# A fused six-layer kernel on 8 cores: router operands in PSUM, gates two chunks ahead of the combine steps, downs four behind, the identity loaded through ScalarE's queue

## The chip, the cores and the metric

One Trainium2 chip, all 8 of its cores. Each core has its own TensorE (PE), VectorE (DVE), ScalarE (ACT), GpSimd (POOL) and SyncE (SP, which here only issues DMAs), its own SBUF and PSUM, and 16 DMA engines. The engines run their own instruction queues in order and meet only through semaphores. The metric is device time in microseconds of the slowest core.

## What is computed

Four sequences of 256 tokens with 256 features go through six residual layers. Two cores share a sequence: both compute all of it, and only the last attention and the last LoRA layer are split into halves of 128 tokens.

```
x = x + 0.5 * moe(layernorm(x))          # MoE 0
x = x + attention_rope(layernorm(x))
x = x + 0.5 * moe(layernorm(x))          # MoE 1, same weights
x = x + 0.5 * lora(layernorm(x))
x = x + attention_landmarks(layernorm(x))
x = x + 0.5 * lora(layernorm(x))

moe: scores = sigmoid(xt @ gate_w.T)                 # 16 experts in 4 groups
     keep the 2 groups with the largest maximum, of them the 4 largest scores
     combine[t, e] = the kept scores, divided by their sum
     g = silu(xt @ W1[e].T) * (xt @ W3[e].T) * combine[:, e]
     y = sum over e of g @ W2[e].T  +  silu(xt @ Ws1.T) * (xt @ Ws3.T) @ Ws2.T
```

Ties in both top-k choices go to the lower index.

## The kernel before

**MoE tiling.** The hidden dimension of the shared expert (352, padded to 384) and of the 16 experts (16 x 176) is laid out as CH = 25 chunks of 128; chunks 0 to SC-1 = 2 are the shared expert and need no combine weight. A chunk has 768 weight columns: up 1, up 3 and down (line 38, CW). All 256 tokens go through every chunk. fp32 is imitated with bf16 pairs: x = xT_hi + xT_lo, w = w_hi + w_lo, g = ghi + glo, and three of the four products. up(c), line 519, is 12 matmuls of 256 columns into a PSUM bank of its own (psH, SLOTS = 4 of them); down(c), line 530, is 6 into psY.

**Splitting the weights.** In MoE 0 each chunk arrives by DMA in one of 10 staging slots. ACT rounds it to w_hi (line 1331, in `split`), POOL computes w_lo = w - w_hi in three parts (line 1317); chunk BY_VECTOR = 1 is done by DVE (split_high, split_low, lines 1346 to 1352). MoE 1 reuses w_hi and w_lo.

**A chunk's way.** PE up(n) -> ACT silu(n) (line 453) -> DVE gated(n) (line 335 for shared chunks, 337 for others; it frees the PSUM bank: h_free) -> DVE combined(n), only from chunk 3 on (line 342, with the combine weights psC in PSUM) -> ACT high(n) = ghi (line 462) -> DVE gated_low(n) = glo (line 349, both inputs in SBUF) -> PE down(n). up(c) waits until gated(c-4) has freed its bank.

**The order in DVE's queue** is written out by hand. After the layer norm and the copies xTf and xT_lo comes routing (line 367), a chain of some 28 small instructions on 128 x 32 elements, with gated(0) to gated(4) and gated_low(0) to (2) placed between them. `link` (class Steps) puts a semaphore wait after an instruction and `link.free` does not. The router ends with comb (line 425), from which PE makes psC by two transposes at chunk COMB_AT = 8 (line 555). Then DVE goes round: combined(n), gated_low(n-1), gated(n+AHEAD) with AHEAD = 4.

**The order in PE's queue**: first_up (chunk 0, with the router's logits inside), then per chunk c up(c), the transposes of comb at c = 8, and down(c-LAG) for c >= LAG = 6. So seven downs, 18 to 24, come behind up(24).

**ACT's queue**: identity doubled (ident2, which PE uses in add_x to add 2x into psY), split of chunk 0, xT_hi, split of 1 to 3, the sigmoid (score), the table load for silu, split of 4, then silu, high and splits by turns.

**Layer norm** (ln_vector, line 229): statistics and variance on DVE, the power -1/2 on POOL (ln_pool, line 265, with the exponent from the constants cf), centring and scaling on DVE, transposes on PE (ln_tensor, line 277). WARM_LN matmuls on unused data go before the transposes. `keep_warm` does nothing else.

**Loads.** SP issues in this order: x (2), the first part of cf (identity, exponents, lt4), chunk 0, gate, chunks 1 to 24, the rest.

Of the kernel before, what the change touches and what calls it, by code (L numbers as in the profile page):

```python
# [24 lines left out]
P = 128  # L25
# [47 lines left out]
CF = {}  # L73
CF_N = _cols(CF, [("ident", P), ("minus_half", NT), ("half", NT), ("lt4", NGRP * NGRP), ("ones", P), ("lt8", LE * LE), ("not_before", 2 * P),
# [47 lines left out]
def build(nc, x_in, gate_in, wall_in, wmisc_in, cf_in, cb_in, out):  # L122
    with ExitStack() as ctx:
# [27 lines left out]
        run = slots("run", 3, NT * (8 + E))  # L151
# [56 lines left out]
        ident2_set, ln_var, ln_root, wq_scaled, dve_steps = (sem(n) for n in ("ident2_set", "ln_var", "ln_root", "wq_scaled", "dve_steps"))  # L208
# [14 lines left out]
        ident2 = sb("ident2", P)[:, :]  # L223
        var_eps, rstd, half_root, root_own = (lnt[:, k * NT:(k + 1) * NT] for k in (0, 1, 4, 5))
# [64 lines left out]

# [25 lines left out]
        def moe_vector(dve, S, src, ready, order=range(NT), split_high=lambda: None, split_low=lambda: None):  # L315
            ln_vector(dve, S, src, ready, order=order)
            split_high()

            for n, k in enumerate((1, 0)):
                dve.wait_ge(S["tp"], k + 1)  # L320
                if n:
                    dve.wait_ge(S["xhi"], 1)
                nc.vector.tensor_copy(tile(xTf, k, SEQ), moe_psT[k][:, 0:SEQ]).then_inc(S["xtf"], 1)
            for k in range(KT):
# [26 lines left out]
            routing(dve, S, gated, gated_low)  # L351
            dve.wait_ge(S["combT"], 1)
            for n in range(SC, CH):
# [3 lines left out]
                if n + AHEAD < CH:  # L357
                    gated(n + AHEAD)
# [8 lines left out]
        def routing(dve, S, gated, gated_low):  # L367
# [5 lines left out]
            col = [rsmall[:, k * NT * E:(k + 1) * NT * E] for k in range(6)]  # L373
            gmax, grank = col[0][:, 0:NT * NGRP], col[0][:, NT * NGRP:2 * NT * NGRP]
            gm3 = gmax.rearrange("p (t g) -> p t g", g=NGRP)
            link(nc.vector.tensor_reduce(gmax, sc4, axis=AX, op=ALU.max))
            shape = [P, NT, NGRP, NGRP]
            other, own = gm3.unsqueeze(2).broadcast_to(shape), gm3.unsqueeze(3).broadcast_to(shape)
            equal_, above_, a = (r[:, 0:NT * NGRP * NGRP].rearrange("p (t e j) -> p t e j", t=NT, j=NGRP) for r in run)
            lower = c_("lt4").rearrange("p (e j) -> p e j", j=NGRP).unsqueeze(1).broadcast_to(shape)  # L380
            link.free(nc.vector.tensor_tensor(above_, other, own, ALU.is_gt))
            link(nc.vector.tensor_tensor(equal_, other, own, ALU.is_equal))
            link(nc.vector.tensor_tensor(a, equal_, lower, ALU.mult))
            link(nc.vector.tensor_tensor(a, a, above_, ALU.add))
            link(nc.vector.tensor_reduce(grank, a, axis=AX, op=ALU.add))
            te = lambda c: c.rearrange("p (t e) -> p t e", e=E)
            masked, above, equal, wts = col[1], col[2], col[3], col[4]
            rank4 = grank.rearrange("p (t g) -> p t g", g=NGRP).unsqueeze(3).broadcast_to([P, NT, NGRP, E // NGRP])
# [3 lines left out]
            top = col[5][:, 0:NT * 8]  # L392
            for t in range(NT):
                link.free(nc.vector.max(top[:, 8 * t:8 * t + 8], masked[:, t * E:(t + 1) * E]))
            link.wait()
            fourth = top.rearrange("p (t k) -> p t k", k=8)[:, :, TOPK - 1:TOPK].broadcast_to([P, NT, E])
            ties = [r.rearrange("p (t e) -> p t e", t=NT) for r in run[0:2]]
            for r in ties:
                link.free(nc.vector.memset(r[:, :, 0:8], 0.0))
            link.free(nc.vector.tensor_tensor(te(above), te(masked), fourth, ALU.is_gt))  # L400
            link.free(nc.vector.tensor_tensor(te(equal), te(masked), fourth, ALU.is_equal))
            link(nc.vector.tensor_tensor(ties[0][:, :, 8:], te(masked), fourth, ALU.is_equal))
            gated_low(0)
            left, wsum = col[0][:, 0:NT], col[0][:, NT:2 * NT]
            link.free(nc.vector.tensor_reduce(left, te(above), axis=AX, op=ALU.add))
            for k in range(4):
                src, dst = ties[k % 2], ties[(k + 1) % 2]
                link(nc.vector.tensor_tensor(dst[:, :, 8:], src[:, :, 8:], src[:, :, 8 - 2 ** k:8 + E - 2 ** k], ALU.add))
                if k % 2:
                    gated(1 + k // 2)  # L410
            link(nc.vector.tensor_scalar(left, left, -1.0, float(TOPK), ALU.mult, ALU.add))
            for t in range(NT):
                link.free(nc.vector.scalar_tensor_tensor(tile(wts, t, E), ties[0][:, t, 8:], left[:, t:t + 1],
                                                         tile(equal, t, E), ALU.is_le, ALU.mult))
# [5 lines left out]
            link(nc.vector.tensor_reduce(wsum, te(wts), axis=AX, op=ALU.add))  # L420
            link(nc.vector.reciprocal(wsum, wsum))
            gated(4)
# [3 lines left out]
                                    wsum.unsqueeze(2).unsqueeze(3).broadcast_to(shape), ALU.mult).then_inc(S["comb"], 1)  # L426
            gated_low(2)
            for n in range(5, SC + AHEAD):
                gated(n)

        def moe_scalar(act, S, split):

# [4 lines left out]
            else:  # L437
                take_x(act, S, NT, rope, [(tile(x, q), rope_core.psP[q]) for q in range(NT)])
            split(range(0, 1))
            for k in range(KT):  # L440
# [3 lines left out]
                nc.scalar.activation(tile(xT_hi, k, SEQ), moe_psT[k][:, 0:SEQ], ACT.Copy).then_inc(S["xhi"], 1)  # L444
            split(range(1, EARLY))
# [26 lines left out]
            for n in range(SC + 1, SC + AHEAD):  # L472
                silu(n)
                split_for(n - 1)
            for n in range(SC, CH):
                if n + AHEAD < CH:
                    silu(n + AHEAD)
                high(n)
                split_for(n + AHEAD - 1)

        def moe_tensor(pe, S):

            ln_tensor(pe, S, moe_psT)

            def add_x():

                pe.wait_ge(ident2_set, 1)
                for q in range(NT):
                    nc.tensor.matmul(psY[q], ident2, tile(x, q), start=True, stop=False, skip_group_check=True)

# [53 lines left out]
            if S is moe[0]:  # L544
                add_x()
            first_up()
            for c in range(CH):
# [4 lines left out]
                if c == COMB_AT:  # L552
# [4 lines left out]
                if c >= LAG:  # L557
                    down(c - LAG)
# [897 lines left out]
```

## Time and profile before

| | us |
|---|---|
| median of 3 runs | 206.95 (205.87 to 207.83) |
| the profiled execution, device time | 206.99 |
| its span on core 2, the slowest | 205.2 |
| spans of the 8 cores | 203.0 to 205.2 |
| median span of each die | 203.5 and 203.6 |

A span runs from a core's first to its last instruction, and the device time of the same execution is 1.8 us more. On the page of core 2, TensorE is busy 183.0 us (89%), its weight loads 139.1 (68%), DVE 140.0 (68%), ACT 104.9 (51%), POOL 63.6 (31%). "Idle before" in a timeline is time in which the engine did nothing ahead of the row, with what ended it as inferred from semaphores; a wait for several is put down to the one that came last by the profile. An instruction of DVE or ACT may start before the one ahead has written all of its results, so durations in a row can overlap.

### The profile page before, as it was taken

The page shows a single profiled execution, that of the slowest core. Times are in us where ns is not written, and L with a number is a line of the kernel's source. Part 1 is how long each engine was busy: PE and PEld are TensorE (multiplying, and loading weights), DVE is VectorE, ACT ScalarE, POOL GpSimd, SP SyncE. Part 2 cuts the span into 40 slices and gives each one's busy share as a digit, 9 for nine tenths or more (in the row PEclk, how much of TensorE's full clock was granted, in tenths as well). Part 3 has the DMA queues.
Part 4 walks back from the last instruction along what each step waited for, and adds up shares of the span by engine and source line. Part 5 has one row for each costly group of instructions (what it writes and reads, how often), then busy time and mean ns, then how long its engine had stood idle before and what let it go on. Part 6 is the DMA issues. An engine that isn't in the chain of part 4 may idle for free.

```text
span 205.2 us, 4247 instructions; the slowest of 8 cores (203.0 to 205.2 us)
## 1 busy us (share of the span) xinstructions
PE 183.0 (89%) x1597; PEld 139.1 (68%) x1597; DVE 140.0 (68%) x382; ACT 104.9 (51%) x245; POOL 63.6 (31%) x95
## 2 busy tenths in 40 slices
PE   7694699999999999897999999999999988898782
PEld 2372588888886354676649898888886646457540
DVE  1678979766768588998256936554658578978652
ACT  2366929776535168998145424233345103659410
POOL 0579999999960105000010000000000104710010
PEclk9999999999999999999699999999999999999998
DMA  5999977699000000000000000000000000000000
GB/s 104 275 290 335 357 238 170 187 280 308 32 0 3 0 0 2 3 0 3 0 0 5 0 3 0 3 0 0 5 0 0 3 0 0 0 0 3 5 0 26
DMA packets 4772, 13.55 MB, mean 66 GB/s; under 512 B 656, under 2 KB 1296, under 8 KB 4624
## 3 DMA queue, kind: packets, MB, share of 16 engines
q1 hardware_dynamic: 4752, 13.28, 21.8%
q8 instruction: 13, 0.21, 0.4%
q14 instruction: 7, 0.06, 0.1%
HBM read 13.14 MB, written 0.13 MB: 65 GB/s over the span
## 4 chain that ended last, share of the span: by engine, by line
PE 60%; DVE 16%; ACT 8%; POOL 5%; DMA 5%; issue 3%; SPq 2%; DVEq 0%; ACTq 0%
PE pp L501 28%; PE pp L536 14%; DMA scratch<-in_wall 5%; POOL w_lo L1317 5%; ACT scratch L700 3%; PE pp L275 2%; ACT scratch L709 2%; DVE scratch L666 2%; PE pp L821 2%; PE pp L952 2%; DVE nmax L660 1%; PE pp L766 1%; DVE stats L234 1%; PE pp L736 1%; DVE xn L250 1%
## 5 line engine op out<-in xcount | busy, mean ns | idle before, releaser
L501 PE MATMUL pp<-xT_hi,w_hi 128*128 128x256 bf16 x200 | 53.9, 273 | 5.2 <-POOL w_lo L1317 5.0
L501 PE MATMUL pp<-xT_hi,w_lo 128*128 128x256 bf16 x200 | 54.0, 273 | 0.3 <-POOL w_lo L1317 0.3
L501 PE MATMUL pp<-xT_lo,w_hi 128*128 128x256 bf16 x200 | 53.5, 272 | 0.0
L1317 POOL TENSOR_TENSOR w_lo<-scratch,w_hi 128x256 bf16<-128x256 f32 x72 | 50.0, 731 | 2.9 <-ACT w_hi L1331 2.8
L268 POOL TENSOR_TENSOR lnt<-lnt,cf 128x2 f32<-128x2 f32 (+1 forms) x6 | 4.1, 690 | 117.9 <-DVE lnt L240 117.9
L453 ACT ACTIVATE silu<-pp 128x256 f32<-128x256 f32 x50 | 18.8, 381 | 35.0 <-PE pp L501 34.9
L337 DVE TENSOR_TENSOR QKT<-silu,pp 128x256 f32<-128x256 f32 x44 | 18.4, 419 | 22.5 <-ACT silu L453 21.9
L536 PE MATMUL pp<-w_hi,ghi 128*128 128x256 bf16 x100 | 27.2, 272 | 0.8 <-DVE glo L349 0.8
L536 PE MATMUL pp<-w_hi,glo 128*128 128x256 bf16 x100 | 27.2, 272 | 0.0
L536 PE MATMUL pp<-w_lo,ghi 128*128 128x256 bf16 x100 | 27.2, 272 | 0.0
L349 DVE TENSOR_TENSOR glo<-g,ghi 128x256 bf16<-128x256 f32 x50 | 26.7, 535 | 0.4
L462 ACT ACTIVATE ghi<-g 128x256 bf16<-128x256 f32 x50 | 20.5, 411 | 10.4 <-DVE g L342 7.0
L501 PEld LDWEIGHTS pp<-xT_hi,w_hi 128*128 128x128 bf16 x200 | 19.3, 98 | 9.6 <-POOL w_lo L1317 6.0
L1331 ACT ACTIVATE w_hi<-scratch 128x768 bf16<-128x768 f32 x24 | 20.0, 836 | 3.4 <-DMA scratch<-in_wall 3.4
L501 PEld LDWEIGHTS pp<-xT_hi,w_lo 128*128 128x128 bf16 x200 | 19.6, 98 | 2.8 <-POOL w_lo L1317 0.5
L501 PEld LDWEIGHTS pp<-xT_lo,w_hi 128*128 128x128 bf16 x200 | 19.6, 99 | 2.2
L342 DVE TENSOR_TENSOR g<-QKT,pp 128x256 f32<-128x256 f32 x44 | 18.2, 415 | 4.0 <-PE pp L555 4.0
L700 ACT ACTIVATE scratch<-pp,nmax 128x256 f32<-128x256 f32 (+1 forms) x48 | 17.6, 493 | 3.0 <-DVE nmax L660 3.0
L275 PE MATMUL pp<-w_hi 128*128 128x512 bf16 x71 | 18.1, 379 | 0.0
L660 DVE TENSOR_REDUCE nmax<-pp 128x4 f32<-128x1024 f32 (+1 forms) x12 | 12.4, 1040 | 2.8 <-PE pp L766 2.6
L779 PE MATMUL pp<-cf,scratch 128*128 128x128 f32 x80 | 12.0, 278 | 1.6 <-DVE scratch L666 1.5
L666 DVE TENSOR_TENSOR scratch<-pp,scratch 128x512 bf16<-128x512 f32 x20 | 13.0, 684 | 0.4 <-ACT scratch L709 0.2
(186 smaller groups left out, 289.3 us busy)
## 6 DMA issues: line engine op xcount, KB each, us to landing
scratch<-in_wall SPq DMA_DIRECT2D x25, 384.0 KB, 6.7
wm<-in_wmisc SPq DMA_DIRECT2D x1, 2312.0 KB, 14.1
cf<-in_const_f SPq DMA_DIRECT2D x1, 353.0 KB, 6.1
x<-in_x SPq DMA_DIRECT2D x2, 128.0 KB, 3.0
cb<-in_const_bf SPq DMA_DIRECT2D x1, 224.0 KB, 6.9
out<-x_own SPq DMA_DIRECT2D x1, 128.0 KB, 1.7
cf<-in_const_f SPq DMA_DIRECT2D x1, 74.0 KB, 3.7
gate<-in_gate SPq DMA_DIRECT2D x1, 16.0 KB, 4.5
```

What stands on the lines that cost most here:

```text
L275: nc.tensor.matmul(ps, src[:, 0:P], src[:, P:P + 512], start=True, stop=True)
L337: nc.vector.tensor_tensor(u_s[n % (2 * SLOTS)], silu_s[n % SLOTS], h3(n), ALU.mult).then_inc(S["h_free"], 1)
L342: nc.vector.tensor_tensor(g_s[n % SLOTS], u_s[n % (2 * SLOTS)], psC, ALU.mult).then_inc(S["g"], 1)
L349: nc.vector.tensor_tensor(glo_s[s], g_s[n % SLOTS], ghi_s[s], ALU.subtract).then_inc(S["glo"], 1)
L453: nc.scalar.activation(silu_s[n % SLOTS], h1(n), ACT.Silu).then_inc(S["silu"], 1)
L462: nc.scalar.activation(ghi_s[n % G_SLOTS], g_s[n % SLOTS], ACT.Copy).then_inc(S["ghi"], 1)
L501: return nc.tensor.matmul((h1(c), h3(c))[m], w[:, at], xs[:, k * SEQ:(k + 1) * SEQ], start=first, stop=last, skip_group_check=(c == 0))
L536: mm = nc.tensor.matmul(psY[q], tile(g[s], q, P), w[:, at], start=(S is moe[1] and c == n == 0), stop=(c == CH - 1 and n == 2), skip_group ...
L666: nc.vector.tensor_tensor(PT_lo[m % 4], psPT[m % 3], PT_hi[m % 4], ALU.subtract).then_inc(S["PT_lo"], 1)
L700: e = nc.scalar.activation(Pr[q][:, (2 * a + c) * nk:(2 * a + c + 1) * nk], psS[q][:, a * 512 + c * nk:a * 512 + (c + 1) * nk], ACT.Exp, b ...
L1317: nc.gpsimd.tensor_tensor(w_lo[:, at], tile(w_stage[c % STAGES], m), w_hi[:, at], ALU.subtract).then_inc(w_lo_done, 1)
L1331: nc.scalar.activation(w_hi[:, c * CW:(c + 1) * CW], w_stage[c % STAGES], ACT.Copy).then_inc(w_hi_done, 1)
```

## The change

- The router's chain writes many of its small results to PSUM (bank 5) and reads one input from there. The group maxima are reduced twice, once to SBUF and once to PSUM. The four scans over 16 experts that count ties become one reduction over overlapping windows, `ending_here` (128 x 32 windows of 16 elements, 512 a partition). The final products read the sum's reciprocal from PSUM.
- gated(2), gated(3), gated_low(1) and gated(4) sit elsewhere in the router: gated_low(1) and gated(4) come behind comb.
- AHEAD becomes 2 in both stages; COMB_AT is 6 in MoE 0, 8 in MoE 1; LAG is 4 and 6. In MoE 0, down(0), (1), (2) go behind up(3), (4), (5).
- In MoE 0, add_x comes before the layer norm's transposes, three more keep_warm matmuls come before first_up, and DVE casts chunk 1 behind the copies xTf.
- In MoE 1, the layer norm only centres; the root goes into a scaled identity (root_diagonal), and the transposes become matmuls with it. ACT copies x out of PSUM behind xT_hi.
- The exponents are set by two memsets on POOL, and POOL no longer waits for the identity. The identity is loaded by a DMA on ACT's queue, the first thing there, and its 4 columns of exponents are gone.

```diff
-AHEAD = 4
-COMB_AT = 8
-LAG = COMB_AT - SC + 1
+WARM_WEIGHTS = 3
+AHEAD = 2, 2
+COMB_AT = 6, 8
+LAG = 4, 6
...
@@ ln_tensor
+                    if S is moe[1]:
+                        pe.wait_ge(S["xn"], NT + q + 1)
+                        tp = nc.tensor.matmul(tile(psT[k], q, P), part, root_diagonal[q], start=True, stop=True,
+                                              skip_group_check=True)
+                    else:
+                        tp = nc.tensor.transpose(tile(psT[k], q, P), part, ident)
...
@@ moe_vector
-            ln_vector(dve, S, src, ready, order=order)
-            split_high()
+            ln_vector(dve, S, src, ready, order=order, normalise=S is moe[0])
+            if S is moe[1]:
+                root_ready(dve, S)
+                for q in range(NT):
+                    nc.vector.tensor_scalar(root_diagonal[q], ident, root_of(q), None, ALU.mult).then_inc(S["xn"], 1)
...
@@ routing
-            link(nc.vector.tensor_reduce(gmax, sc4, axis=AX, op=ALU.max))
+            link.free(nc.vector.tensor_reduce(gmax, sc4, axis=AX, op=ALU.max))
+            link(nc.vector.tensor_reduce(gmax_ps, sc4, axis=AX, op=ALU.max))
...
-            for k in range(4):
-                src, dst = ties[k % 2], ties[(k + 1) % 2]
-                link(nc.vector.tensor_tensor(dst[:, :, 8:], src[:, :, 8:], src[:, :, 8 - 2 ** k:8 + E - 2 ** k], ALU.add))
-                if k % 2:
-                    gated(1 + k // 2)
+            ending_here = ties[:, :, 1:1 + E]
+            ending_here = bass.AP(ending_here.tensor, ending_here.offset, [*ending_here.ap, [1, E]])
+            link.free(nc.vector.tensor_reduce(left, te(above_ps), axis=AX, op=ALU.add))
+            link.free(nc.vector.tensor_reduce(te(rank_ps), ending_here, axis=AX, op=ALU.add))
+            link.wait()
+            gated(1)
             link(nc.vector.tensor_scalar(left, left, -1.0, float(TOPK), ALU.mult, ALU.add))
...
-            gated_low(1)
-            link(nc.vector.tensor_tensor(wts, wts, above, ALU.add))
-            link(nc.vector.tensor_tensor(wts, wts, score[:, :], ALU.mult))
+            link(nc.vector.tensor_tensor(equal_ps, wts_low, above_ps, ALU.add))
+            link(nc.vector.tensor_tensor(wts, equal_ps, score[:, :], ALU.mult))
+            gated(2)
+            link(nc.vector.tensor_reduce(wsum_ps, te(wts), axis=AX, op=ALU.add))
+            link(nc.vector.reciprocal(wsum_ps, wsum_ps))
             gated(3)
...
+            gated_low(1)
+            gated(4)
             gated_low(2)
...
@@ moe_tensor
+                if S is moe[0] and SC <= c < 2 * SC:
+                    down(c - SC)
-                if c == COMB_AT:
+                if c == COMB_AT[moe.index(S)]:
...
-                if c >= LAG:
-                    down(c - LAG)
-            for c in range(CH - LAG, CH):
+                if c >= lag and not (S is moe[0] and c - lag < SC):
+                    down(c - lag)
+            for c in range(CH - lag, CH):
                 down(c)
...
@@ queues
-            sp.dma_start(cf[:, 0:FIRST], cf_in[:, 0:FIRST]).then_inc(ld_ident, 16)
+            nc.scalar.dma_start(cf[:, 0:FIRST], cf_in[:, 0:FIRST]).then_inc(ld_ident, 16)
```

## Rows read from the trace of the kernel before

**Rows 1.** List of cores: span and mean granted clock.
```profile
core 2: 205.2 us, clock 0.988
...
core 7: 204.6 us, clock 0.998
```

**Rows 2.** Timeline of TensorE, MoE 0: start, us, what, idle before it.
```profile
20.58 0.27 PE L501 MATMUL pp<-xT_hi,w_hi 128*128 128x256 bf16 x1 [1.90 <-POOL w_lo L1317]
...
25.79 0.27 PE L501 MATMUL pp<-xT_hi,w_hi 128*128 128x256 bf16 x1 [1.78 <-POOL w_lo L1317]
```

**Rows 3.** Timeline of POOL.
```profile
15.84 43.72 POOL L1317 TENSOR_TENSOR w_lo<-scratch,w_hi 128x256 bf16<-128x256 f32 x63 [0.59 <-ACT w_hi L1331]
...
104.33 0.72 POOL L268 TENSOR_TENSOR lnt<-lnt,cf 128x2 f32<-128x2 f32 x1 [23.82 <-DVE lnt L240]
```

**Rows 4.** Timeline of DVE, MoE 0.
```profile
13.34 0.70 DVE L382 TENSOR_TENSOR run<-rsmall 128x32 f32<-128x32 f32 x1
...
25.23 0.42 DVE L337 TENSOR_TENSOR QKT<-silu,pp 128x256 f32<-128x256 f32 x1
...
26.62 0.70 DVE L425 TENSOR_TENSOR comb<-rsmall 128x256 f32<-128x256 f32 x1
...
31.73 0.41 DVE L342 TENSOR_TENSOR g<-QKT,pp 128x256 f32<-128x256 f32 x1
32.06 0.91 DVE L349 TENSOR_TENSOR glo<-g,ghi 128x256 bf16<-128x256 f32 x1
```

**Rows 5.** Busy time by stretch: engines in turn, clock, DMA share, GB/s.
```profile
25.80:60.90 35.10, 35.10 (x322) 31.50 (x323) 25.71 (x58) 21.14 (x48) 33.76 (x48) 1.00 0.61 176
```

**Rows 6.** Timeline of DVE, MoE 1.
```profile
109.69 0.18 DVE L382 TENSOR_TENSOR run<-rsmall 128x32 f32<-128x32 f32 x1
109.91 0.19 DVE L383 TENSOR_TENSOR run<-run,cf 128x32 f32<-128x32 f32 x1
...
121.58 0.42 DVE L342 TENSOR_TENSOR g<-QKT,pp 128x256 f32<-128x256 f32 x1 [3.31 <-PE pp L555]
...
122.58 0.42 DVE L349 TENSOR_TENSOR glo<-g,ghi 128x256 bf16<-128x256 f32 x1
```

**Rows 7.** Timeline of TensorE, last downs of MoE 0 and MoE 1.
```profile
62.57 0.27 PE L536 MATMUL pp<-w_hi,ghi 128*128 128x256 bf16 x1 [0.38 <-DVE glo L349]
...
154.67 0.27 PE L536 MATMUL pp<-w_hi,ghi 128*128 128x256 bf16 x1 [0.38 <-DVE glo L349]
```

**Rows 8.** Timeline of ACT, MoE 0.
```profile
14.92 0.84 ACT L1331 ACTIVATE w_hi<-scratch 128x768 bf16<-128x768 f32 x1 [0.79 <-DMA scratch<-in_wall]
15.67 0.64 ACT L453 ACTIVATE silu<-pp 128x256 f32<-128x256 f32 x2
```

**Rows 9.** Single lines: duration ns min/median/max, first and last start.
```profile
L1218 DVE TENSOR_REDUCE lsmall<-pp x2: 167/171/175, 162.6 to 198.4; 128x2 f32<-128x16 f32 x1, 128x1 f32<-128x8 f32 x1
...
L1234 DVE TENSOR_REDUCE lsmall<-ltmp x2: 266/332/399, 164.7 to 200.0; 128x16 f32<-128x256 f32 x1, 128x8 f32<-128x128 f32 x1
...
L285 PE MATMUL pp<-cf,xn x4: 272/300/329, 105.7 to 106.4; 128*128 128x128 f32 x4
...
L956 PE MATMUL pp<-wm,xTf x8: 379/379/379, 72.5 to 74.0; 128*128 128x256 f32 x8
```

**Rows 10.** Chain of waits of cores 2 and 7; ACT timeline of core 7.
```profile
65.75 0.77 DVE stats L234 x2
...
66.65 0.77 DVE stats L234 x2
...
15.20 0.64 ACT L453 ACTIVATE silu<-pp 128x256 f32<-128x256 f32 x2
```

**Rows 11.** Chain of waits at the start; busy time of one early stretch.
```profile
1.63 0.42 SPq L1294
...
3.00:3.50 0.50, 0.50 (x3) 0.22 (x2) 0.43 (x1) 0.00 (x0) 0.00 (x0) 1.00 0.46 16
```

**Rows 12.** Busy time of the end of the rope attention.
```profile
97.00:102.00 5.00, 4.80 (x36) 3.69 (x36) 1.19 (x3) 0.62 (x4) 0.00 (x0) 0.66 0.00 0
```

More of the change, by code:

```diff
@@ L349, in gated_low @@
                 nc.vector.tensor_tensor(glo_s[s], g_s[n % SLOTS], ghi_s[s], ALU.subtract).then_inc(S["glo"], 1)
-            routing(dve, S, gated, gated_low)
+            ahead = AHEAD[moe.index(S)]
+            routing(dve, S, gated, gated_low, ahead)
             dve.wait_ge(S["combT"], 1)
@@ L356, in moe_vector @@
                     gated_low(n - 1)
-                if n + AHEAD < CH:
-                    gated(n + AHEAD)
+                if n + ahead < CH:
+                    gated(n + ahead)
             gated_low(CH - 1)
@@ L384, in routing @@
[L384 to L388, printed above, removed]
+            link.free(nc.vector.tensor_tensor(equal_, other, own, ALU.is_equal))
+            link(nc.vector.tensor_tensor(before_[:, :, :, 0], other, own, ALU.is_gt))
@@ L425, in routing @@
             nc.vector.tensor_tensor(c4, te(wts).unsqueeze(3).broadcast_to(shape),
-                                    wsum.unsqueeze(2).unsqueeze(3).broadcast_to(shape), ALU.mult).then_inc(S["comb"], 1)
+                                    wsum_ps.unsqueeze(2).unsqueeze(3).broadcast_to(shape), ALU.mult).then_inc(S["comb"], 1)
+            gated_low(1)
+            gated(4)
             gated_low(2)
-            for n in range(5, SC + AHEAD):
+            for n in range(5, SC + ahead):
                 gated(n)
         def moe_scalar(act, S, split):
+            ahead = AHEAD[moe.index(S)]
             nc.scalar.preload_act_table(ACT.Sigmoid)
@@ L444, in moe_scalar @@
                 nc.scalar.activation(tile(xT_hi, k, SEQ), moe_psT[k][:, 0:SEQ], ACT.Copy).then_inc(S["xhi"], 1)
+            if S is moe[1]:
+                take_x(act, S, NT, rope, [(tile(x, q), rope_core.psP[q]) for q in range(NT)])
             split(range(1, EARLY))
@@ L471, in moe_scalar @@
                 split_for(n)
-            for n in range(SC + 1, SC + AHEAD):
+            for n in range(SC + 1, SC + ahead):
                 silu(n)
@@ L475, in moe_scalar @@
             for n in range(SC, CH):
-                if n + AHEAD < CH:
-                    silu(n + AHEAD)
+                if n + ahead < CH:
+                    silu(n + ahead)
                 high(n)
-                split_for(n + AHEAD - 1)
+                split_for(n + ahead - 1)
         def moe_tensor(pe, S):
-            ln_tensor(pe, S, moe_psT)
+            lag = LAG[moe.index(S)]
             def add_x():
+                for q in range(NT):
+                    pe.wait_ge(ld_x[q], 16)
                 pe.wait_ge(ident2_set, 1)
@@ L489, in add_x @@
                     nc.tensor.matmul(psY[q], ident2, tile(x, q), start=True, stop=False, skip_group_check=True)
+            if S is moe[0]:
+                add_x()
+            ln_tensor(pe, S, moe_psT)
             def logits():
@@ L544, in moe_tensor @@
             if S is moe[0]:
-                add_x()
+                keep_warm(WARM_WEIGHTS, src=zeros)
             first_up()
```

77 lines of the change are left out of this document (38 added, 39 removed).

## The prediction

> **What bounds the kernel now.** Read first the list of cores [rows 1], then, for the slowest, the timelines of TensorE, POOL, DVE and ACT, and last the chains of waits of two cores beside each other. The kernel's time is that of its slowest core, and the cores differ by 2.2 us. I follow core 2 (205.2 us), then ask what the others do. The page names TensorE as 89% busy; where it is not is told by its own timeline. In the first mixture-of-experts stage (MoE 0, to about 65.8 us) it waits 1.90 us at 20.58 and 1.78 us at 25.79 before an up product [rows 2]. The trace puts these waits down to POOL's w_lo, but POOL had delivered: from 15.84 us it runs 63 subtractions in 43.72 us, 0.69 us each, 2.08 us a chunk [rows 3], so the part for chunk 5 was there at 19.2 and that for chunk 7 at about 23.3. What did end then is DVE: gated(3) starts at 25.23 and takes 0.42 us [rows 4], up(7) starts at 25.79, and up(c) waits on h_free of chunk c-4; up(5) waits in the same way on gated(1). So the router, in DVE's queue ahead of them, holds TensorE. From 25.79 on TensorE is full: 35.10 of 35.10 us in the next window [rows 5], at 1.97 us for an up (12 x 0.109 = 1.31) and a down (0.66).
>
> Why is the router slow? The same 32-column comparison (L382) takes 0.70 us in MoE 0 and 0.18 in MoE 1, where POOL is idle [rows 4, 6]; subtracting glo takes 0.91 and 0.42. Beside them, products with one input in PSUM (L342) take 0.41 while POOL works [rows 4, 6]. Only instructions with both inputs in SBUF lose, some 0.4 us each.
>
> The last stretch counts too: after the last up product (its last matmul issues at 60.7 and 152.8) TensorE has seven downs left and waits for glo before the third: 0.54 us from one matmul's slot to the next, seen as an idle of 0.38, at 62.57 in MoE 0 and at 154.67 in MoE 1 [rows 7]. DVE reaches that glo only behind gated(24).
>
> **The change, part by part.** *Router.* It begins when ACT has made score, but gated(0) waits for silu(0), which ACT reaches only after splitting chunk 4, landed at 14.9: silu(0) starts at 15.67 [rows 8]. So everything the router saves ahead of gated(0) (four contended comparisons) is worth nothing: 16.1 stays. After it, at moe-1 pace (0.22 us for a dependent small step, L382 to L383 [rows 6]; about half for an independent one; 0.34 for a gated, whose successor starts before its 0.42 are over):
> - gated(0), two max, three comparisons: 1.1, low(0) may start at 17.2. It still has both inputs in SBUF: 0.8, to 18.0.
> - left 0.1, then the single reduce that replaces four scans. It reads 512 elements; a 256-element reduce takes 0.40 (L1234), a small one 0.17 (L1218) [rows 9], so 0.62: 18.7.
> - gated(1) 0.34; six small steps 1.0: 20.0. gated(2) 0.34, sum and reciprocal 0.44, gated(3) 0.34, comb 0.4 instead of 0.70: comb at 21.5, against 27.3 before [rows 4]. low(1) follows: 22.4.
>
> So comb comes 5.8 us earlier. But TensorE does not simply gain this. *Order of the downs.* down(0), (1), (2) now stand behind up(3), (4), (5), and TensorE's queue is in order. down(0) needs low(0): TensorE, done with up(3) at 16.0, waits until 18.0. Then up(4) to 20.0, and down(1) needs low(1), which DVE issues behind comb: it waits again until 22.4. down(1) 23.05, up(5) 24.4, down(2) 25.0, up(6) 26.35, two transposes 26.6, up(7) 27.9. down(3) needs low(3): from 26.75 combined(3), gated(5), combined(4) at 0.34 each and low(3) 0.88 give 28.7. From there it is full: down(3), 17 ups and 21 more downs, 0.66 + 22.3 + 13.8 = 36.7, to 65.4, plus the wait of the tail. Lag 4 leaves downs 20 to 24 after up(24); with two chunks ahead, low(22) is the first behind gated(24), ready 1.85 us after up(24) (as 154.67 - 152.8 [rows 7]) where TensorE wants it at 1.31: wait 0.54, as before. End: 65.9, against 65.75 now. On core 2 the two rearrangements cancel.
>
> On other cores they don't. After silu(0) nothing of this chain depends on luck with POOL, so each core ends 65.9 - 15.7 = 50.2 us after its silu(0). Core 7 now has silu(0) at 15.20 and ends MoE 0 at 66.65 [rows 10]: 51.45 us, where core 2 takes 50.1, because more contended steps fell together. It gains 1.25 us.
>
> *Loads.* The identity leaves SP's queue, where its issue takes 0.42 us between x and the first weights [rows 11]. DMA engines are half idle just then: 0.46 busy at 16 GB/s in 3.0 to 3.5 [rows 11]. So the weights can land up to 0.47 us earlier (the slot), all of it passed on through silu(0); none if landings are set by throughput. I take 0.4. On ACT the issue stands ahead of a table load with 3 us of slack. POOL's two memsets lie in its empty first 5 us; add_x moves into TensorE's wait for xn; the later cast of chunk 1 on DVE only frees xTf sooner. Each is hidden there and costs at most the 0.6 us of its own if the cover were gone.
>
> *MoE 1, normalisation.* Centring no longer waits for the root on POOL; two scalings of the identity do, and the transposes become true fp32 products. Before, POOL's root starts at 104.33 and takes 0.72 [rows 3], two centrings follow, and the transposes start at 105.7 [rows 9]. Now the variance stands behind the first centring, some 0.4 us, so the root comes at 105.4 and the first scaled identity (a small step) at 105.7: the same. A 256-column fp32 product is two records; four such products start their eight within 1.5 us [rows 9], so 0.43 a product and 0.22 for 128 columns; four end at 106.6, as the transposes do now. I take 0; bounds -0.1, and +0.8 if each costs a full 0.43. The two x copies (0.66) moved behind xT_hi lie in ACT's wait for logits, and TensorE asks for them only at chunk 2.
>
> *MoE 1, ahead 2.* The router has slack there (comb is made 3 us before TensorE asks), so its speed buys nothing. The tail: low(18) to low(22) are now in time for seven downs, and the 0.54 us wait goes. But up(9) needs gated(5), which DVE now issues behind combined(3), which waits for the transposes of comb: transposes end at +0.38, two DVE steps to +1.18, while down(2) covers until +0.88: a new wait of 0.34. Net -0.2.
>
> **What a page would say against it.** L342 (one input in PSUM) and L349 (none) both take 0.42 us in MoE 1, and a 16-element reduce from PSUM 0.17 [rows 6, 9], so reads of PSUM cost nothing extra; no row shows DVE writing PSUM. The Trainium skill (VectorE: DVE Perf Modes, section on the TRN2 errata) puts DVE's fixed cost at 58 cycles from SBUF and 120 with PSUM as source, 65 ns more by its clock. With that on the twelve such steps behind gated(0), an estimate by this page, comb would be 0.8 us later and the whole some 0.6 us slower than my sum.
>
> **Sum.** Core 2, whose TensorE clock fell to 0.66 in 97 to 102 us [rows 12] and which lost about 1.5 us by it (from the end of MoE 0 to its own end it takes 139.4 us, core 7 138.0 [rows 1, 10]; 0.66 is a mean of stretches at 1.2 and at 2.4 GHz), would go from 205.2 by +0.15 - 0.4 - 0.2 to 204.75. Core 7 would go from 204.6 to 202.75. If a core again has such a clock stretch, the slowest improves by 0.45; if none, the slowest is a core like 2 without it, 203.3, better by 1.9 (of which the clock, not the change, gives most). With two chances in three for such a stretch on one of eight cores, as in the one execution there is, -0.9. The profiled execution took 206.99 us for a span of 205.2 and the median shown is 206.95, so nothing has to be shifted: 206.1.
>
> **Rivals.**
> - *POOL's pace is the bound.* If low(0) and low(1) come earlier than I have it, TensorE fills every gap and is limited by w_lo alone: POOL's part for chunk 24 at 58.9 - 0.4 [rows 3] (15.84 + 43.72 less one subtraction), up(24) to 59.8, tail 3.8: 63.6 on core 2, 2.15 less than now, 204.6 for the kernel (206.99 - 2.15 - 0.2), less without the low clock. For it: both waits of TensorE (2.0 and 2.4 us) hang on one glo each. Against: low(1) stands behind comb in the code. 0.2.
> - *PSUM writes or the 512-element reduce cost more.* About 0.07 us on each of twelve steps or 0.5 on the reduce: comb and low(1) 0.8 later, everything behind too: 206.9, no gain. 0.2 (the page above speaks for it, the read rows against).
> - *The operand in PSUM does not free DVE of POOL* (the change doesn't do what it says). Then seven steps behind gated(0) cost 0.4 more each, low(1) comes at 25.2, and since TensorE now stops there instead of working on ups, all of 2.8 us reaches the end: 208.9, or 209.7 if the fp32 products below are dear too. It makes the change slower by more than 1% from 2.9 us of such cost. Against it: L342 at 0.41 beside a busy POOL. 0.06.
> - *Transposes as products cost 0.8*, nothing else different: 206.9. 0.07, within the second in its effect.
>
> **How the numbers follow.** My case (205.2 to 206.8) has 0.47, the first rival 0.2, those at 206.9 0.27, the slow one 0.06. This kernel can be told from no change to about 1%, 2.07 us. Faster by that (under 204.9): the first rival and a tenth of mine, 0.25. Slower (over 209.0): 0.08 with an unlucky clock. Same: 0.67. The range leaves out the fastest end of the first rival and the slow one: 204.0 to 208.0.
>
> **What would show it.** Comb made near 21.5 instead of 27.3, its small steps at 0.2 us. TensorE idle before down(0) and down(1), about 2 us each; full from about 28.7. MoE 0 ending near 65.4 on a core like 2. MoE 1 with no wait before the third last down, and one of 0.3 before up(9). The forecast is wrong if low(1) is early, if small steps with PSUM take 0.25 or more, or if cores no longer differ by their first landings.

## The result, and the profile after

The changed kernel takes 206.06 us (median, 205.09 to 207.69); the kernel before, beside it on the same chip, 206.97. The ratio is 0.9951, 95% interval 0.9934 to 0.9968: 0.5% faster, which is real but under the 1% to which the prediction ("the text" below) can tell a change. The forecast said 206.1. The total held; as the stages below show, it held partly because two errors of opposite sign met.

In the profiled execution of the changed kernel (205.89 us, [rows 1] had 206.99) another core is the slowest, with a lower granted clock than the rest. List of cores, span and mean granted clock:

```profile
core 0: 202.4 us, clock 0.994
core 1: 201.8 us, clock 0.994
core 2: 203.8 us, clock 0.985
core 3: 204.1 us, clock 0.979
...
core 7: 202.6 us, clock 0.997
```

The slowest core hides what a stage gained, so I cut all eight cores at the same marks: the start of silu(0), of comb, of the first layer-norm statistics of the rope layer (end of MoE 0), of the second statistics of MoE 1's layer norm, of its first MAX8, and of the LoRA layer's first statistics (end of MoE 1). Means over the eight cores of one execution each, in us:

| kernel | silu(0) | comb | end of MoE 0 | silu(0) to that end | MoE 1: statistics to MAX8 | MoE 1: statistics to its end |
|---|---|---|---|---|---|---|
| before | 14.80 | 26.14 | 65.57 | 50.77 | 8.13 | 55.27 |
| changed | 14.71 | 20.20 | 64.22 | 49.51 | 8.49 | 55.49 |
| changed, run again | 14.52 | 19.86 | 63.88 | 49.36 | 8.49 | 55.49 |

MoE 0 gives 1.35 us (1.26 of it behind silu(0)), and MoE 1 takes 0.22 back. Both MoE 1 figures agree between the cores to 0.01 us, so a loss as small as that is plain in them. The MoE 0 figure is coarser: over the six profiled executions in which MoE 0 is that of the changed kernel, or differs only in the place of the cast or of the identity's load, the mean of silu(0) to the end runs from 49.34 to 49.61. The rope layer takes 36.1 us in both, or 37.5 on the core with a clock stretch, as core 2 had one in [rows 12] and core 3 has now:

```profile
97.00:102.00 5.00, 4.58 (x26) 3.03 (x26) 1.23 (x4) 1.62 (x3) 0.00 (x0) 0.72 0.00 0
```

The columns are those of [rows 12]. The granted clock of 0.72 is a mean of stretches at 1.2 and 2.4 GHz; core 2, which had 0.66 there before, now has 1.00.

**The router**, timeline of DVE, core 2 (start, duration, what, idle before it), to be held against [rows 4]:

```profile
13.61 0.20 DVE L402 TENSOR_TENSOR pp<-pp,rsmall 128x32 f32<-128x32 f32 x1
13.72 0.18 DVE L403 TENSOR_TENSOR run<-pp,rsmall 128x32 f32<-128x32 f32 x1
...
15.27 0.42 DVE L348 TENSOR_TENSOR g<-silu,pp 128x256 f32<-128x256 f32 x1 [0.65 <-ACT silu L470]
...
17.01 0.95 DVE L362 TENSOR_TENSOR glo<-g,ghi 128x256 bf16<-128x256 f32 x1 [0.81 <-ACT ghi L479]
...
17.99 0.68 DVE L423 TENSOR_REDUCE pp<-run 128x32 f32<-128x512 f32 x1
...
19.88 0.19 DVE L432 TENSOR_TENSOR rsmall<-pp,score 128x32 f32<-128x32 f32 x1
...
20.44 0.18 DVE L434 TENSOR_REDUCE pp<-rsmall 128x2 f32<-128x32 f32 x1
20.66 0.18 DVE L435 RECIPROCAL pp<-pp 128x2 f32<-128x2 f32 x1
20.87 0.42 DVE L350 TENSOR_TENSOR QKT<-silu,pp 128x256 f32<-128x256 f32 x1
21.21 0.41 DVE L439 TENSOR_TENSOR comb<-rsmall,pp 128x256 f32<-128x256 f32 x1
21.54 0.42 DVE L362 TENSOR_TENSOR glo<-g,ghi 128x256 bf16<-128x256 f32 x1
```

"pp" is PSUM. The small comparisons take 0.18 to 0.20 us while POOL works, 0.70 before; the reduce over 512 elements 0.68; comb 0.41 instead of 0.70, and it is done at 21.6 where [rows 4] had it at 27.3. The only contended instruction left in the chain is glo, at 17.01.

**TensorE** waits in other places than in [rows 2]. Its timeline on core 7, rows with idle time:

```profile
17.29 0.27 PE L558 MATMUL pp<-w_hi,ghi 128*128 128x256 bf16 x1 [0.56 <-DVE glo L362]
21.28 0.27 PE L558 MATMUL pp<-w_hi,ghi 128*128 128x256 bf16 x1 [1.87 <-DVE glo L362]
27.30 0.27 PE L558 MATMUL pp<-w_hi,ghi 128*128 128x256 bf16 x1 [0.40 <-DVE glo L362]
...
62.55 0.27 PE L558 MATMUL pp<-w_hi,ghi 128*128 128x256 bf16 x1 [0.38 <-DVE glo L362]
```

These are down(0), down(1), down(3) and, at the tail, the third of the last downs, whose 0.38 is unchanged from [rows 7]. As there, what TensorE loses is 0.16 more than the idle time, since a matmul's 0.27 holds a slot of only 0.11: 2.03 us before down(1).

### The profile page after: what moved, and what is told of

It reads as the page before. It is cut to its first block, busy times and chain, and to the rows that moved or that the text cites. A ratio compares the mean times of both kernels' runs of the same rounds, so it can differ in the third digit from the quotient of the medians.

```text
span 204.1 us, 4254 instructions; the slowest of 8 cores (201.7 to 204.1 us)
## 1 busy us (share of the span) xinstructions
PE 184.0 (90%) x1604; PEld 140.8 (69%) x1604; DVE 132.9 (65%) x374; ACT 104.6 (51%) x245; POOL 63.7 (31%) x97
## 3 DMA queue, kind: packets, MB, share of 16 engines
q1 hardware_dynamic: 4608, 13.20, 21.6%
## 4 chain that ended last, share of the span: by engine, by line
PE 62%; DVE 19%; ACT 9%; DMA 4%; issue 3%; SPq 1%; POOL 0%; ACTq 0%; DVEq 0%
PE pp L523 28%; PE pp L558 15%; DMA scratch<-in_wall 4%; ACT scratch L724 3%; PE pp L278 2%; ACT scratch L733 2%; DVE scratch L690 2%; PE pp L845 2%; PE pp L976 2%; DVE nmax L684 1%; DVE xn L253 1%; PE pp L790 1%; DVE stats L237 1%; PE pp L760 1%; PE pp L803 1%
## 5 line engine op out<-in xcount | busy, mean ns | idle before, releaser
L523 PE MATMUL pp<-xT_hi,w_hi 128*128 128x256 bf16 x200 | 54.5, 276 | 1.8 <-ACT xT_hi L459 1.2
L523 PE MATMUL pp<-xT_hi,w_lo 128*128 128x256 bf16 x200 | 54.6, 276 | 0.4 <-POOL w_lo L1342 0.3
L523 PE MATMUL pp<-xT_lo,w_hi 128*128 128x256 bf16 x200 | 54.2, 276 | 0.0
L271 POOL TENSOR_TENSOR lnt<-lnt 128x2 f32<-128x2 f32 (+1 forms) x6 | 4.1, 689 | 115.3 <-DVE lnt L243 115.3
L558 PE MATMUL pp<-w_hi,glo 128*128 128x256 bf16 x100 | 27.3, 273 | 0.0
L362 DVE TENSOR_TENSOR glo<-g,ghi 128x256 bf16<-128x256 f32 x50 | 24.6, 492 | 0.4
```

The source lines that it names most:

```text
L362: nc.vector.tensor_tensor(glo_s[s], g_s[n % SLOTS], ghi_s[s], ALU.subtract).then_inc(S["glo"], 1)
L523: return nc.tensor.matmul((h1(c), h3(c))[m], w[:, at], xs[:, k * SEQ:(k + 1) * SEQ], start=first, stop=last, skip_group_check=(c == 0))
L558: mm = nc.tensor.matmul(psY[q], tile(g[s], q, P), w[:, at], start=(S is moe[1] and c == n == 0), stop=(c == CH - 1 and n == 2), skip_group ...
```

## The experiments

All kernels below are edits of the changed one, timed against the kernel before on the same chip. A ratio of one kernel moves from one such comparison to the next: the changed kernel itself came out at 0.9951 and, when run again on another chip, at 0.9922 [0.9899, 0.9946]. So ratios are good for the sign and for a per cent, and the stage times, which are far steadier, for the rest: the medians of e3 to e7 (205.7 to 206.2) differ too little to tell them from the changed kernel, also where 205.4 (e3) or 205.7 (e4) was expected.

> The changed kernel, unchanged, as an anchor for the kernels that run beside it: MoE 0 ends 49.5 us after silu(0) on the mean of the cores, MoE 1 takes 55.49 us; ratio to before 0.995.

206.1 us, ratio 0.9922. The stages are in the table above.

### Is it the operand in PSUM?

```diff
-            gmax_ps, grank_ps, top_ps = (psG[:, 256 + k * 16: ...
-            equal_ps, above_ps, rank_ps, wsum_ps = (psG[:, 320 + k * NT * E: ...
+            gmax_ps, grank_ps, top_ps = (rtmp[:, 256 + k * 16: ...
+            equal_ps, above_ps, rank_ps, wsum_ps = (rtmp[:, 320 + k * NT * E: ...
```

> The changed kernel with the router's intermediate results in an SBUF tile instead of PSUM, nothing else changed. Theory A (the PSUM operand frees DVE of POOL): in MoE 0 seven two-input steps behind gated(0) take about 0.6 us instead of 0.2, comb is made 2 to 3 us later (near 24), TensorE stops for that long before down(1), and MoE 0 ends on average about 2 us later than the changed kernel's 64.2 us, near 66; kernel 208 us. MoE 1 unchanged to 0.1 us. Rival B (the gain is the new order, PSUM does not matter): MoE 0 ends at 64.2 us, kernel 206.1.

210.69 us, ratio 1.0164 [1.0093, 1.0235]: slower than the kernel before. silu(0) to the end of MoE 0 takes 53.95 us, 4.4 more than the changed kernel, where 2 were expected. Same instructions in the same order; only the small results lie in SBUF. Timeline of DVE, core 3:

```profile
12.72 0.22 DVE L403 TENSOR_TENSOR rtmp<-rtmp,rsmall 128x32 f32<-128x32 f32 x1
12.87 0.70 DVE L404 TENSOR_TENSOR run<-rtmp,rsmall 128x32 f32<-128x32 f32 x1
...
17.59 0.67 DVE L424 TENSOR_REDUCE rtmp<-run 128x32 f32<-128x512 f32 x1
...
20.05 0.61 DVE L432 TENSOR_TENSOR rtmp<-rsmall,rtmp 128x32 f32<-128x32 f32 x1
20.70 0.59 DVE L433 TENSOR_TENSOR rsmall<-rtmp,score 128x32 f32<-128x32 f32 x1
...
22.41 0.99 DVE L440 TENSOR_TENSOR comb<-rsmall,rtmp 128x256 f32<-128x256 f32 x1
23.32 0.89 DVE L363 TENSOR_TENSOR glo<-g,ghi 128x256 bf16<-128x256 f32 x1
```

The instructions with two inputs in SBUF are back at 0.6 to 0.7, comb at 0.99; the reduce, with one input, takes 0.67 against 0.68 with its result in PSUM. So an input in PSUM is what frees DVE (the second step of this pair, L433 here and L432 in the changed kernel, and comb have their result in SBUF in both), and a result in PSUM costs nothing that can be seen here. The Trainium skill (SBUF — State Buffer, section Who interferes with whom) says that a DVE instruction with two SBUF inputs contends with a GpSimd instruction that reads SBUF, and that one with at most one doesn't, outside the 2-port perf modes. The two timelines agree in that each slow row has both inputs in SBUF. The reverse does not hold: L403 here takes 0.22, and low(1) in the changed kernel 0.42, with both inputs in SBUF while POOL works.

Behind silu(0), comb comes 2.6 us later (mean 8.10 against 5.50). Of the 5.9 us by which the change brings it forward (11.35 to 5.50) the operand in PSUM is thus worth 2.6. The other 3.3 belong to the single reduce in place of four scans and to the steps moved behind comb, which no run separates.

The stage lost more than those 2.6. Where the rest went, busy time by stretch of core 3 (PE, its weight loads, DVE, ACT, POOL, then granted clock, DMA share, GB/s):

```profile
20.00:24.30 4.30, 0.00 (x0) 0.00 (x0) 4.13 (x10) 2.32 (x5) 4.30 (x7) 0.81 1.03 326
24.30:27.00 2.70, 2.65 (x13) 1.88 (x14) 0.72 (x2) 0.00 (x0) 2.70 (x5) 0.50 1.04 328
27.00:32.00 5.00, 5.00 (x37) 3.96 (x36) 0.79 (x3) 0.72 (x3) 0.42 (x1) 0.75 0.63 206
```

TensorE stands at down(1) for 4.51 us, and when it starts again it is granted 0.50, the 1.2 GHz level: 24 matmuls from 24.36 to 29.43, 0.21 us each instead of 0.11. This core loses 6.2 us against the same core of the changed kernel. comb starts 2.8 later behind silu(0); comb and low(1), both contended now, add 1.0; so down(1) starts 9.92 us behind silu(0) instead of 6.10. From there to the end it is 45.51 us instead of 43.12, and the 24 slow matmuls alone cost 2.45. ACT, with ghi(3) at the head of its queue, waits for DVE's combined(3) and thus for TensorE's transposes of comb, so it splits no weights, and POOL pauses for 5.46 us; but TensorE does not wait for weights afterwards (behind 24.36 it is idle only for 0.29 before down(3) and for 0.38 in the tail). So one stall of TensorE cost its own length and then the clock. All eight cores of this kernel have a stretch at 0.50 to 0.65 between 20 and 30 us; no core of the changed kernel is below 1.00 between 18 and 32 us, with waits of 1.87 us and less at down(1).

### Is it the router, or the new order?

```diff
-AHEAD = 2, 2
-COMB_AT = 6, 8
-LAG = 4, 6
+AHEAD = 4, 2
+COMB_AT = 8, 8
+LAG = 6, 6
...
-                if S is moe[0] and SC <= c < 2 * SC:
-                    down(c - SC)
```

> The changed kernel, but MoE 0 in the order of before (4 chunks ahead, comb at chunk 8, lag 6, no early downs), router still in PSUM. Theory A (router in PSUM lets the gates come early; the new order then lets TensorE spend the time on downs): MoE 0 ends near 65.2 us, between before (65.6) and the changed kernel (64.2); kernel about 207. Rival C (the PSUM operands alone bring the gain, the early downs only hold TensorE up): MoE 0 ends at 64.2 or earlier, kernel 206 or less.

207.26 us, 0.9993 [0.9957, 1.0028]. silu(0) to the end of MoE 0: 49.89 us. From 50.77 that is 0.88 for the router as changed (the operands in PSUM, the single reduce, the places of the gated steps in its code) and the smaller edits of MoE 0, and the new order brings 0.38 more. Beside the scatter of 49.34 to 49.61 given above, the 0.38 is good to some 0.15. With the old lag TensorE has ups to do where the changed kernel has early downs; its timeline on core 3, and below it POOL's:

```profile
14.78 0.28 PE L523 MATMUL pp<-xT_hi,w_hi 128*128 128x256 bf16 x1 [0.24 <-POOL w_lo L1340]
16.67 0.28 PE L523 MATMUL pp<-xT_hi,w_hi 128*128 128x256 bf16 x1 [0.40 <-POOL w_lo L1340]
18.74 0.28 PE L523 MATMUL pp<-xT_hi,w_hi 128*128 128x256 bf16 x1 [0.59 <-POOL w_lo L1340]
20.63 0.28 PE L523 MATMUL pp<-xT_hi,w_hi 128*128 128x256 bf16 x1 [0.40 <-POOL w_lo L1340]
```

```profile
11.37 12.75 POOL L1340 TENSOR_TENSOR w_lo<-scratch,w_hi 128x256 bf16<-128x256 f32 x19 [1.17 <-ACT w_hi L1354]
```

With DVE fast, TensorE meets POOL's pace: an up alone takes 1.31 us and POOL delivers one in 2.0 (three parts of 0.67). An up needs the first two parts of its chunk; counted from 11.37 these are there at 14.7, 16.7, 18.7 and 20.8 for chunks 3 to 6, within 0.15 us of the starts of the four ups. Here the releaser named is thus the real one; gated(1) and gated(2), which free the banks of ups 5 and 6, are done at 18.05 and 19.45. comb is made 6.0 us sooner behind silu(0) than before in this kernel (5.39 for 11.35), and 0.9 of that reaches the end.

### The three early downs

```diff
-                if S is moe[0] and SC <= c < 2 * SC:
-                    down(c - SC)
...
-                if c >= lag and not (S is moe[0] and c - lag < SC):
+                if c >= lag:
```

> The changed kernel with down(0) to down(2) of MoE 0 in the plain order of lag 4 (down(0) behind up(4), down(1) behind up(5), down(2) behind up(6)), so TensorE does one more up before it needs low(0) and low(1). My step said that TensorE is held before down(1) because low(1) stands behind comb (1.87 us idle in the changed kernel): then this order fills that wait with an up and MoE 0 ends about 0.7 us earlier, at 63.5, held from there by POOL's pace; kernel 205.4. Rival D (the place of the downs is neutral since the work only moves): MoE 0 ends at 64.2, kernel 206.1. If the changed order was the better one: 0.5 us or more later.

206.15 us, 0.9916 [0.9884, 0.9948]; silu(0) to the end of MoE 0: 48.78, 0.73 less than the changed kernel and 1.1 less than the old order of the second experiment. Timeline of TensorE, core 3; the changed kernel has, on that core, 1.87 before down(1) and 0.40 before down(3):

```profile
15.18 0.28 PE L523 MATMUL pp<-xT_hi,w_hi 128*128 128x256 bf16 x1 [0.40 <-POOL w_lo L1340]
17.06 0.28 PE L523 MATMUL pp<-xT_hi,w_hi 128*128 128x256 bf16 x1 [0.40 <-POOL w_lo L1340]
21.47 0.27 PE L558 MATMUL pp<-w_hi,ghi 128*128 128x256 bf16 x1 [0.81 <-DVE glo L362]
```

Idle times of 2.27 us have become 1.61: 0.66 of the 0.73. Taking the downs early costs time. DVE makes low(1) no sooner for it (on this core it starts 5.54 us behind silu(0) in the changed kernel and 5.44 here), and TensorE stands at down(1) with ups behind it that it could do.

### MoE 1: its layer norm, and where comb is transposed

```diff
-                    if S is moe[1]:
-                        pe.wait_ge(S["xn"], NT + q + 1)
-                        tp = nc.tensor.matmul(tile(psT[k], q, P), part, root_diagonal[q], ...
-                    else:
-                        tp = nc.tensor.transpose(tile(psT[k], q, P), part, ident)
+                    tp = nc.tensor.transpose(tile(psT[k], q, P), part, ident)
...
-            ln_vector(dve, S, src, ready, order=order, normalise=S is moe[0])
+            ln_vector(dve, S, src, ready, order=order)
```

> The changed kernel with the layer norm of MoE 1 as before (scaled on DVE, then transposes), nothing else changed. In the changed kernel the stretch from the second statistics to the router's max is 8.49 us, before it was 8.13. Theory E (the products with the scaled identity cost it): back to 8.13, kernel 0.36 us faster than the changed one, 205.7. Rival F (the x copies moved behind xT_hi, or something in the router, cost it): stays at 8.4 or more.

206.1 us, 0.9914 [0.9882, 0.9947]. Statistics to MAX8 is 8.13 again, and MoE 1 takes 55.14 us against 55.49. So the scaled identity costs 0.36 us, and the rest of what the change does to MoE 1 gives 0.13 (55.27 to 55.14). The steps of the 0.36 are in the changed kernel's timelines of DVE, POOL and TensorE, core 2:

```profile
101.32 0.43 DVE L237 BATCH_NORM_STATS2 stats<-pp 128x6 f32<-128x256 f32 x1 [0.81 <-PE pp L845]
...
102.47 0.16 DVE L243 TENSOR_SCALAR lnt<-mv 128x2 f32<-128x2 f32 x1
...
103.47 0.48 DVE L329 TENSOR_SCALAR root_diagonal<-cf,lnt 128x128 f32<-128x128 f32 x2 [0.45 <-POOL lnt L271]
105.07 0.76 DVE L335 COPY xTf<-pp 128x256 f32<-128x256 f32 x2 [1.12 <-PE pp L291]
```

```profile
102.71 0.72 POOL L271 TENSOR_TENSOR lnt<-lnt 128x2 f32<-128x2 f32 x1 [22.75 <-DVE lnt L243]
```

```profile
103.90 1.13 PE L291 MATMUL pp<-root_diagonal,xn 128*128 128x128 f32 x8 [0.24 <-DVE root_diagonal L329]
```

and in the kernel before, DVE and TensorE, core 2:

```profile
103.33 0.43 DVE L234 BATCH_NORM_STATS2 stats<-pp 128x6 f32<-128x256 f32 x1 [0.84 <-PE pp L821]
...
106.72 0.85 DVE L323 COPY xTf<-pp 128x256 f32<-128x256 f32 x2 [0.64 <-PE pp L285]
```

```profile
105.68 1.00 PE L285 MATMUL pp<-cf,xn 128*128 128x128 f32 x4
```

From the statistics to the first product is 2.58 us now and 2.35 before; from the first product to xTf 1.17 and 1.04. Together 0.36. The products themselves are cheap (1.13 for eight records, 1.00 for four). The 0.23 is that POOL starts 1.39 us after the statistics instead of 1.00 [rows 3], and that what comes behind the root (a scaled identity, 0.43 from its start to the product) takes nearly as long as the centring that it replaces.

```diff
-COMB_AT = 6, 8
+COMB_AT = 6, 7
```

> Only the place of comb's transposes in MoE 1 moves, from chunk 8 to chunk 7 (MoE 0 untouched). Theory: the 0.34 us that TensorE loses before up(9) of MoE 1 comes from DVE's gated(5), which stands behind combined(3), which waits for those transposes; a chunk earlier they are covered by one more up and down product, so the wait goes: MoE 1 (second statistics to the statistics behind it) from 55.49 to 55.1 us, and the kernel 0.2 to 0.4 us faster than the changed one (205.7 to 205.9). Rival: the wait only moves to a later up product or to the tail, and MoE 1 stays at 55.4 to 55.5.

205.72 us, 0.9924 [0.9895, 0.9954]; MoE 1 takes 55.05 us, 0.44 less. In the changed kernel up(9) waits, as its TensorE timeline on core 2 shows:

```profile
120.27 0.27 PE L558 MATMUL pp<-w_hi,glo 128*128 128x256 bf16 x1
...
120.83 0.27 PE L523 MATMUL pp<-xT_hi,w_hi 128*128 128x256 bf16 x1 [0.28 <-DVE QKT L350]
```

From one matmul to the next that is 0.56 where a slot is 0.11, so 0.45 is lost, and 0.44 is what the edit gives. With the transposes a chunk earlier no row of TensorE between 106 and 157 us shows idle time on that core.

### The loads, and the cast of chunk 1

```diff
+            sp.dma_start(cf[:, 0:FIRST], cf_in[:, 0:FIRST]).then_inc(ld_ident, 16)
...
-            nc.scalar.dma_start(cf[:, 0:FIRST], cf_in[:, 0:FIRST]).then_inc(ld_ident, 16)
```

> The changed kernel with the identity's DMA back in SP's queue, between x and chunk 0; nothing else. My step said that the weights land 0.4 us earlier without it: then silu(0) starts 0.4 us later here than in the changed kernel beside it (mean of the cores), and the kernel is 0.4 us slower. Rival G (the landings are set by throughput, the slot costs nothing): silu(0) at the same time to 0.2 us, kernel the same; the profile of the changed kernel speaks for this, as its silu(0) came only 0.1 us before that of the kernel before.

205.94 us, 0.9914 [0.9882, 0.9946], against 0.9922 for the changed kernel beside it: no difference. Its silu(0) is at 14.84 us, 0.32 behind the changed kernel in that pair, but that is inside the scatter: over the nine profiled kernels with the identity on ACT's queue the mean of silu(0) runs from 14.52 to 15.31 (14.89 over all), and the two with it on SP's queue have 14.80 and 14.84. What does differ is chunk 0: its split on ACT starts at 6.90 and 6.98 with the identity on SP's queue, and at 6.95 to 7.53 (mean 7.22) with it on ACT's. The weights' issue comes 0.48 us earlier (1.62 instead of 2.10 us), but they land no sooner. For chunk 0 this is inconclusive beyond "not earlier". The other small edits at the start (add_x, the three keep_warm products, POOL's memsets) have no run of their own.

```diff
             ln_vector(...)
+            split_high()
...
                 nc.vector.tensor_copy(tile(xTf, k, SEQ), ...
-            split_high()
```

> The changed kernel with DVE's cast of chunk 1 back ahead of the copies xTf; nothing else. In the changed kernel up(1) waits for DVE's w_lo until 11.2 to 13.4 us, before it started at 11.6. Theory H (hidden, since up(3) waits for POOL anyway): MoE 0 minus silu(0) stays at 49.5 on most cores, also where DVE was late, to 0.1 us on the mean. Rival I (the late chunk 1 delays silu(1), ghi(0) and with them low(0) and comb on cores whose chunk 1 lands late, as core 2 with 50.4): the mean falls by 0.2 us or more and no core is above 49.7.

205.82 us, 0.9919 [0.9885, 0.9953]; silu(0) to the end of MoE 0: 49.50 against 49.51. Hidden either way, as the text had it.

### All that helps

The edits of e3, e4 and e7 in one kernel: downs in plain order, MoE 1's layer norm as before, transposes at 6 and 7. The cast of chunk 1 stays where the change has it.

> The changed kernel with the three parts put together that the runs so far speak for: downs of MoE 0 in the plain order of lag 4, the layer norm of MoE 1 as before, and comb of MoE 1 transposed at chunk 7 instead of 8, so that gated(5) is made before up(9) asks for it. If the parts add: MoE 0 minus silu(0) 48.8, MoE 1 55.49 - 0.36 - 0.34 = 54.8, together 1.4 us less than the changed kernel; ratio to before 0.988. If the wait before up(9) only moves: MoE 1 at 55.14.

204.48 us (203.6 to 204.69), ratio 0.984 [0.9815, 0.9865]: 1.6% faster than the kernel before and below every median of this study. silu(0) to the end of MoE 0: 48.73; MoE 1: 54.70. By the single edits one expects 49.51 - 0.73 = 48.78 and 55.49 - 0.36 - 0.44 = 54.69: the parts add up. List of its cores:

```profile
core 2: 200.9 us, clock 1.000
...
core 6: 202.5 us, clock 0.988
```

## Why the prediction held, and where its steps did not

**Router, held.** comb was forecast to be done 5.8 us behind silu(0) (21.5 less 15.67). Seven cores have 5.5 to 6.1, with a mean of 5.8. That core 2 has 21.6 where the text wrote 21.5 is luck: its silu(0) came 0.9 earlier than the text took it, and a stretch of low clock (below) gave that back. Dependent small steps run at 0.22, PSUM or not, and the reduce's slot is 0.71 where 0.62 was taken. The rival of dearer PSUM writes falls with this: at 65 ns on twelve steps comb would have been done 6.6 us behind silu(0). By the cycle table of the Trainium skill (VectorE: DVE Perf Modes, the section on the TRN2 errata) a step with a PSUM source would be dearer by an estimated 65 ns. L403 with an input in PSUM and its result in SBUF takes 0.18, L382 without PSUM [rows 6] also 0.18, so these rows do not show it. The rival that a PSUM operand frees nothing falls by the first experiment.

**What held TensorE, only partly right.** The text named DVE alone, and the early downs as the reason why its gain would not come through; the third experiment bears that out with 0.73 us. But POOL's pace, put at 0.2 as a rival, already shows once the early downs are out of the way: at ups 3 and 4 in that experiment, and at ups 3 to 6 in the second. The bound is shared. As an outcome (204.6) the rival did not come true.

**The waits before down(0) and down(1), mis-sized.** 2.0 and 2.4 us were forecast. Lost before down(0) are 0.72 on core 7 and nothing on cores 2 and 3. The term that failed is "done with up(3) at 16.0", read off the kernel before: up(1) waits for DVE's w_lo of chunk 1, to 13.44 on core 2, and up(3) is done at 18.93 there and at 17.04 on core 3. On these two cores the clock is part of it: they were granted 0.50 for some 3 us from up(1) on, and at full clock the 36 matmuls of three ups take 3.9 us, which on core 2 ends at 17.4. Cores 4 and 5, at full clock, lose 0.2 us or less there. Lost before down(1) are 2.03 on cores 3 and 7, 1.21 on core 2. Here the failed term is "low(0) and low(1) 0.8 each": low(1) takes 0.42 on all eight cores, low(0) between 0.43 and 0.98. The wait before down(3), 0.8 in the text (28.7 less 27.9), is 0.56.

**The end of MoE 0, held in kind, 0.7 us off in size.** 50.2 us behind silu(0) were forecast, alike on every core. Seven cores have 49.1 to 49.7, and core 2 has 50.42; the mean is 49.51. On core 3 the difference splits as follows: down(1) starts 6.10 us behind silu(0) where the text has 6.73 (22.4 less 15.67), mostly by the cheaper glos, and from there to the end it is 43.12 where it has 43.5, of which the shorter wait at down(3) is 0.24. Core 7, at 51.45 before, has 49.68. What sets core 2 apart is the clock. Its busy time in 14 to 16 us, and its timeline of ACT:

```profile
14.00:16.00 2.00, 2.00 (x12) 1.38 (x10) 1.21 (x8) 1.16 (x3) 2.00 (x4) 0.50 0.98 281
```

```profile
16.22 0.39 ACT L470 ACTIVATE silu<-pp 128x256 f32<-128x256 f32 x1 [1.05 <-PE pp L523]
16.50 0.41 ACT L479 ACTIVATE ghi<-g 128x256 bf16<-128x256 f32 x1
```

Granted 0.50, up(1) takes 2.5 us instead of 1.31. ACT stands 1.05 us for silu(1), and ghi(0) behind it starts 1.70 us behind silu(0); on core 4 that is 0.92, although its up(1) starts later, at 13.78, with the clock at 1.00.

**Loads, failed.** 0.4 us were expected through silu(0); the mean moved from 14.80 to 14.71, and over all profiles not at all. The lower bound, nothing, was the case; that throughput sets the landings, the text's reason for it, no run shows by itself. This took back some of what the previous point gave.

**MoE 1's layer norm, failed.** It was taken at 0 with bounds of -0.1 and +0.8; it costs 0.36. The text put the root right (0.4 behind) but took the scaled identity for a small step, 0.3 us from the root (105.4) to the first product (105.7); it is 0.47, of which 0.43 pass from the start of the scaling to the product. The products cost 0.13 more than the transposes.

**MoE 1 two ahead, held.** The new wait before up(9) is there, 0.45 us where 0.34 was forecast, and that of the tail (0.54) is gone: -0.13 measured, -0.2 forecast.

**The sum.** As means over the cores, the text has -0.4 for the loads and -0.57 behind silu(0) (50.77 to 50.2), measured are -0.09 and -1.26: MoE 0 came out 0.38 us better than forecast. MoE 1 was to give 0.2 and takes 0.22: 0.42 worse. The two errors nearly cancel, and the median fell by the 0.9 us that were forecast. The spread that the clock adds was in the text and is in the lists: again one core had a stretch at a lower clock at the end of the rope layer and was the slowest. But the 0.9 was a mix of 0.45 with such a stretch and 1.9 without, at two chances in three. In nine of the eleven profiled executions of this study one or two cores have it in the rope layer (1.4 to 1.7 us), so the first case was nearly the rule, and for it the text had too little: the two profiled executions, both with one, differ by 1.1 us in the slowest span (205.2 and 204.1). That the total came out at 206.1 is luck in this respect too.

## What to carry to other kernels

Before gathering a saving on an engine that others wait for, ask which engine is the next late one: here 6.0 us of DVE's were worth 0.9, since TensorE then ran at POOL's pace. In an in-order queue a product whose operand is late must not stand ahead of one that is ready. When an operand is replaced by one that another engine must first make, count the time from its start to its reader; and read stage times core by core, since these resolved 0.1 us where the kernel's median did not resolve 0.4.

## What the hardware showed unasked

- A stall of TensorE can cost more than its length. With the operand in SBUF it stood for 4.51 us (granted clock 0.81 in that stretch), was then granted 0.50, and the next 13 matmuls took 2.65 us, where 1.4 is the time at 0.109 each. The waits of 1.87 us in the changed kernel left it at 1.00. For waits of about 2 us the length alone does not tell: with the operand in SBUF, core 7 waited 2.05 us before down(0) and was granted 0.50 from 20 to 24 us, core 5 waited 2.03 and was granted 1.00.
- How long a contended instruction takes hangs on when it starts against POOL's stream of 0.70 us subtractions. In the changed kernel low(0) takes 0.43 to 0.98 us on the eight cores, but low(1), right behind comb, 0.42 on all eight; in the kernel before, low(1), behind two contended steps, 0.84 or 0.85 on all eight. With the operand in SBUF, where comb ahead of it is contended (0.99), low(1) takes 0.89 on core 3. That the instruction ahead sets the phase is my reading; no run moves it alone.
